# Reordering the softmax and the normalisations of a pipelined graph layer, with TensorE's loop written out

## The edit

It changes the order of the instructions, not what is computed. Exponentials go to a buffer `ex` of their own, beside `sc`, so that the absolute maximum (of use only for the zero-row test) can be taken after the subtraction. VectorE takes the maxima of both tiles first, then the absolute maxima, and normalises both tiles of quad `d` late in the step instead of one at the end of the step before. GpSimd subtracts for both tiles before the second batch norm. ScalarE takes tile 1's exponential ahead of the first copies of k. TensorE's steps are all written out, without a loop. The core of the diff:

```diff
@@ GpSimd, body
+                        if d is not None:
+                            root(d, 0)
...
+                                batch_norm(a, 0)
+                        if a is not None:
+                            pool.wait_ge(bn_applied, a.value(8, 4))
                         if c is not None:
                             shift(c, 0)
-                        if a is not None and not a.before(1):
-                            batch_norm(a, 1)
                         if d is not None:
-                            if a is not None:
-                                pool.wait_ge(bn_applied, a.value(8, 8))
                             root(d, 1)
                         if c is not None:
                             shift(c, 1)
                         if a is not None:
+                            if not a.before(1):
+                                if c is not None:
+                                    pool.wait_ge(shifted, c.value(2, 2))
+                                batch_norm(a, 1)
+                            pool.wait_ge(bn_applied, a.value(8, 8))
                             pool.wait_ge(var1, a.value(1, 1))
                             nc.gpsimd.tensor_tensor(rs1, ve1, minus_half[:, 0:2], ALU.pow).then_inc(root1, 1)
-                        if c is not None:
-                            root(c, 0)
@@ ScalarE, body
+                        if c is not None:
+                            exponential(c, 1)
+                        if b is not None:
                             k_out(b, 0)
                             k_out(b, 1)
                         if c is not None:
                             probs_out(c, 0)
-                            exponential(c, 1)
@@ VectorE, body
                             double_adj(c)
                             add_bias(c, 0)
+                            maxima(c, 0)
                         if b is not None:
                             transposed_low(b, 0)
                             transposed_low(b, 1)
-                        if c is not None:
-                            maxima(c, 0)
                         if d is not None:
                             second_residual(d, 1)
                         if c is not None:
                             add_bias(c, 1)
-                            totals(c, 0)
+                            maxima(c, 1)
+                            nonzero(c, 0)
+                            inverses(c, 0)
                             scale_probs(c, 0)
-                            maxima(c, 1)
-                        if d is not None:
-                            second_norm(d, 1)
+                            nonzero(c, 1)
                         if a is not None:
                             first_layer(a, 0)
                         if c is not None:
-                            totals(c, 1)
+                            inverses(c, 1)
                             scale_probs(c, 1)
-                            o_transposed_low(c, 0)
                         if a is not None:
                             first_layer(a, 1)
                             first_variance(a)
+                        if d is not None:
+                            second_norm(d, 0)
+                            second_norm(d, 1)
+                        if c is not None:
+                            o_transposed_low(c, 0)
+                        if a is not None:
                             first_norm(a)
                         if c is not None:
                             o_transposed_low(c, 1)
                             second_residual(c, 0)
-                            second_norm(c, 0)
@@ TensorE
-                    pipeline(pe, body)
+                    pipeline(pe, body, NQ - 1, NQ - 1)
```

More of the change, by code:

```diff
@@ L719, in graph_layers @@
             sc = part(2, H, N)
+            ex = part(2, H, N)
             pT = part(H // 2, P)
@@ L771, in graph_layers @@
             root2 = sem("root2")
-            shifted = sem("shifted")
             relu_res = sem("relu_res")
@@ L783, in graph_layers @@
             absmax_done = sem("absmax_done")
-            tot_done = sem("tot_done")
             tot_inv = sem("tot_inv")
             inv_done = sem("inv_done")
+            shifted = sem("shifted")
+            tot_done = sem("tot_done")
             probs_scaled = sem("probs_scaled")
@@ L809, in first_batch_norm, with pipeline @@
                 ins.then_inc(bn_applied, 4)
-            def pipeline(eng, body, loop_to=NQ - 1):
+            def pipeline(eng, body, loop_to=NQ - 1, loop_from=3):
                 def step(s):
                     body(*(s + n if s.i is not None or 0 <= s.k + n < NQ else None for n in (1, 0, -1, -2)))
-                steps(eng, step, -1, 3, loop_to, NQ + 1, 4)
+                steps(eng, step, -1, loop_from, loop_to, NQ + 1, 4)
             with nc.Block() as block:
@@ L832, in body @@
                                          ).then_inc(adj_loaded, 16)
-                        if d is not None:
-                            store(d, 1)
                         if a is not None and (a.i is not None or a.k + 1 < NQ):
@@ L837, in body @@
                             load_zx(sp, a + 1)
-                        if c is not None:
-                            store(c, 0)
+                        if d is not None:
+                            store(d, 0)
+                            store(d, 1)
                     pipeline(sp, body, NQ - 5)
@@ L849, in shift @@
                     def shift(q, t):
-                        if q.i is not None or q.k + 2 < NQ:
-                            pool.wait_ge(bn_applied, (q + 2).value(8, 4 * t + 4))
                         pool.wait_ge(max_done, q.value(2, t + 1))
-                        pool.wait_ge(absmax_done, q.value(2, t + 1))
-                        nc.gpsimd.tensor_tensor(sc[:, t, :, :], sc[:, t, :, :],
+                        if not q.before(1):
+                            pool.wait_ge(pT_done, q.value(2, t - 1))
+                        nc.gpsimd.tensor_tensor(ex[:, t, :, :], sc[:, t, :, :],
                                                 mx[:, t, :].unsqueeze(2).to_broadcast([P, H, N]),
@@ L861, in batch_norm @@
                         pool.wait_ge(zx_loaded, q.value(32, 32))
[L862 to L866, removed]
                         for k, op in enumerate((ALU.mult, ALU.add)):
@@ L880, in body @@
                     def body(a, b, c, d):
+                        if d is not None:
+                            root(d, 0)
                         if a is not None:
-                            if not a.before(3):
-                                pool.wait_ge(root2, (a + -3).value(2, 1))
-                            if not a.before(1):
+                            if d is not None:
+                                pool.wait_ge(root2, d.value(2, 1))
+                            elif not a.before(1):
                                 pool.wait_ge(root1, a.value(1))
-                            batch_norm(a, 0)
+                            if a.before(1):
+                                pool.wait_ge(zx_loaded, 32)
+                                first_batch_norm(pool, nc.gpsimd, 0, experts(pool, a, 0))
+                            else:
+                                batch_norm(a, 0)
+                        if a is not None:
+                            pool.wait_ge(bn_applied, a.value(8, 4))
                         if c is not None:
                             shift(c, 0)
-                        if a is not None and not a.before(1):
-                            batch_norm(a, 1)
                         if d is not None:
-                            if a is not None:
-                                pool.wait_ge(bn_applied, a.value(8, 8))
                             root(d, 1)
@@ L940, in exponential @@
                         act.wait_ge(shifted, c.value(2, t + 1))
-                        nc.scalar.activation(sc[:, t, :, :], sc[:, t, :, :], ACT.Exp).then_inc(exp_done, 1)
+                        nc.scalar.activation(ex[:, t, :, :], ex[:, t, :, :], ACT.Exp).then_inc(exp_done, 1)
                     def probs_out(c, t):
@@ L1032, in add_bias @@
                         if not c.before(1):
-                            dve.wait_ge(pT_done, c.value(2, t - 1))
-                            dve.wait_ge(tot_done, c.value(2, t - 1))
+                            dve.wait_ge(shifted, c.value(2, t - 1))
+                            dve.wait_ge(absmax_done, c.value(2, t - 1))
                         nc.vector.scalar_tensor_tensor(out=sc[:, t, :, :], in0=psS.rearrange("p (h m) -> p h m", m=N), scalar=SCALE,
@@ L1041, in maxima, with nonzero, inverses @@
                         dve.wait_ge(biased, c.value(2, t + 1))
+                        nc.vector.tensor_reduce(mx[:, t, :], sc[:, t, :, :], AX.X, ALU.max).then_inc(max_done, 1)
+                    def nonzero(c, t):
                         if not c.before(1):
-                            dve.wait_ge(shifted, c.value(2, t - 1))
```

(12 more changed lines are left out.)

## What the kernel has to compute

```python
y = (out - m) * inv * bn_gamma[top1][:, None, :] + bn_beta[top1][:, None, :]
x = _layernorm(x + relu(y))                                   # first layer
a = jnp.einsum('bhnd,bhmd->bhnm', q, k) * scale + (adj + adj)[:, None]
row_nonzero = jnp.any(a != 0, axis=-1, keepdims=True)
a = jnp.where(row_nonzero, a, -jnp.inf)
p = jax.nn.softmax(a, axis=-1)
p = jnp.where(jnp.isnan(p), 0.0, p)
o = jnp.einsum('bhnm,bhmd->bhnd', p, v)
x = _layernorm(x + o.transpose(0, 2, 1, 3).reshape(B, N, D) @ Wo.T)
```

## Where the time went without the edit

| what | value |
|---|---|
| time, median of 3 | 1448.05 us |
| the profiled execution's own time | 1447.2 us |
| its span | 1445.4 us |
| granted TensorE clock, mean | 0.974 of full speed |
| busy PE, PE's weight loads, DVE, ACT, POOL | 1308.0, 1092.2, 981.7, 700.0, 634.8 us |
| the same, 700 to 1100 us (400 us) | 375.5, 313.4, 301.9, 195.1, 194.4 us |
| granted clock, 700 to 1100 us | 1.00 |
| idle before the transposes of the probabilities (L1191), PE records, whole run, all waits for the scaling on DVE (L1066) | 54.6 us |
| tile subtraction on POOL (L854), exponential on ACT (L941), total on DVE (L1054), scaling on DVE (L1066), one each | 1.9, 1.1, 1.2, 1.2 us |

### Profiler output for the unedited kernel

How to read it: one execution, slowest core, us unless ns; L and a number is a source line. 1 busy time by engine, 2 the same in 40 slices (tenths; PEclk the granted TensorE clock), 3 DMA queues, 4 the chain that set the end, 5 groups by cost and what they waited for, 6 DMA issues and landing times. The chain is left out here.

```text
span 1445.4 us, 31277 instructions
## 1 busy us (share of the span) xinstructions
PE 1308.0 (90%) x9862; PEld 1092.2 (76%) x9863; DVE 981.7 (68%) x1679; ACT 700.0 (48%) x1519; POOL 634.8 (44%) x496
## 2 busy tenths in 40 slices
PE   6769999939999999999999899989998999999995
PEld 6758888728877777777777787878777877777783
DVE  3455555464777777777777777777777777777765
ACT  3436666634544554544444444445544455454441
POOL 0004444456545444444444555555554444444411
PEclk9989999978999999999999999999999999999996
DMA  8934344451111111111111111111111111111100
GB/s 249 298 93 95 87 93 88 91 176 58 39 47 46 54 47 48 46 46 62 59 49 54 49 46 46 47 47 46 47 46 48 49 51 46 48 46 48 45 17 30
DMA packets 69542, 98.58 MB, mean 68 GB/s; under 512 B 24128, under 2 KB 24128, under 8 KB 69440
## 3 DMA queue, kind: packets, MB, share of 16 engines
q1 hardware_dynamic: 69440, 97.04, 22.2%
HBM read 62.94 MB, written 34.08 MB: 67 GB/s over the span
## 5 line engine op out<-in xcount | busy, mean ns | idle before, releaser
L873 POOL TENSOR_TENSOR big<-big 64x512 f32<-64x512 f32 x248 | 348.7, 1406 | 92.8 <-issue 38.5
L941 ACT ACTIVATE big<-big 128x1024 f32<-128x1024 f32 x64 | 67.9, 1060 | 303.5 <-POOL big L854 303.2
L924 ACT ACTIVATE big<-ps 32x256 f32<-32x256 f32 x512 | 191.4, 374 | 36.9 <-PE ps L1139 30.8
L1139 PE MATMUL ps<-xTh,w_h 128*128 128x256 f32 x1024 | 171.0, 289 | 1.8 <-DVE xTl L1018 1.4
L1139 PE MATMUL ps<-xTl,w_h 128*128 128x256 f32 x1024 | 162.0, 280 | 0.0
L1139 PE MATMUL ps<-xTh,w_l 128*128 128x256 f32 x1024 | 161.8, 280 | 0.0
L899 POOL TENSOR_TENSOR big<-big,minus_half 128x2 f32<-128x2 f32 x32 | 22.4, 701 | 315.0 <-DVE big L1006 315.0
L1139 PEld LDWEIGHTS ps<-xTh,w_h 128*128 128x128 f32 x1024 | 138.5, 189 | 16.4 <-issue 11.9
L1168 PE MATMUL ps<-big 128*64 128x256 f32 x1024 | 126.7, 390 | 13.8 <-issue 13.5
L1139 PEld LDWEIGHTS ps<-xTl,w_h 128*128 128x128 f32 x1024 | 138.6, 189 | 0.0
L1139 PEld LDWEIGHTS ps<-xTh,w_l 128*128 128x128 f32 x1024 | 138.5, 188 | 0.0
(11 more groups left out here) (148 smaller groups left out, 2625.6 us busy)
## 6 DMA issues: line engine op xcount, KB each, us to landing
big<-in_x SPq DMA_DIRECT2D x64, 512.0 KB, 5.3
z_scratch<-zs SPq DMA_DIRECT2D x132, 128.0 KB, 2.2
big<-z_scratch SPq DMA_DIRECT2D x32, 512.0 KB, 4.2
out<-big SPq DMA_DIRECT2D x64, 256.0 KB, 2.1
z_sums<-in_expert_w SPq DMA_DIRECT2D x16, 256.0 KB, 4.3
zs<-in_adjT SPq DMA_DIRECT2D x32, 64.0 KB, 4.1
big<-in_adj SPq DMA_DIRECT2D x32, 64.0 KB, 2.0
big<-in_wqT SPq DMA_DIRECT2D x1, 1024.0 KB, 5.6
```

Of the source, the lines that this page charges most:

```text
L873: nc.gpsimd.tensor_tensor(zt, zt, tab[rows, k, ds(e[g], 1), :].rearrange("p a d -> p (a d)"), op).then_inc(bn_applied, 1)
L924: ins = nc.scalar.activation(kz[b.slot(2)][rows, c_, :, j * N:(j + 1) * N], ring(RING_K[c_])[rows, 0:2 * P].rearrange("p (g n) -> p g n", ...
L941: nc.scalar.activation(sc[:, t, :, :], sc[:, t, :, :], ACT.Exp).then_inc(exp_done, 1)
L1139: ins = pe.matmul(dst, lhs(c_), rhs(c_), start=(n == 0), stop=(n == 3 * C - 1))
```

## Measured

The edit saved 5.1% of the run time.

The kernel after takes 1375.72 us, the median of 4 runs (1374.01 to 1376.53); its ratio to the kernel before is 0.9486, with a 95% interval of 0.9464 to 0.9509. The profiled execution took 1376.53 us, and its span is 1374.4 us, 71.0 us less than before.

What follows compares the result with a forecast made beforehand. The prediction took TensorE to bound the second program: a step 2.2 us shorter over the loop's 28 steps is 62 us, and 1448 less 62 gives 1386 us, between 1370 and 1410.

Steps and rivals of the forecast that it cites:

- the wait for tile 1's scaling: TensorE's second program: in a 34.21 us step, tile 1's probability transposes wait 2.37 us for VectorE's scaling; without it 31.84 us.
- the second subtraction moves up: GpSimd: tile 1's subtraction starts some 2.6 us after tile 0's, not 9.4; about 3 to 4 us credited at its scaling.
- a turn of TensorE's loop: TensorE's second program: each turn stops 2.61 us against the usual 0.36; worth little by itself, would show once the wait goes.
- the pauses of 0.36 us: TensorE's second program: these pauses stay, since the steps already written out have them too.
- A step of 31.9 us: TensorE's second program: a step takes about 31.9 us, 2.2 us less, which over the loop's 28 steps is 62 us.
- the steps outside the loop: The few steps outside the loop's 28 were left as they are, with no gain counted.
- The way it might have ended slower: VectorE's fuller first half or the early exponential holds projections or tile 0's chain some 3 us a step: about 1470 us; slower 0.04.
- tile 0's chain: First batch norm, subtraction, exponential, not shortened: tile 0's scaling ends at 908.47 us, just when its transposes start; the next limit.

## Review

### Why the prediction was right, and where its sum was short

**The main cause.** The kernel became faster, 1375.72 against 1450.26 us in the same rounds, since GpSimd no longer puts a batch norm between the two subtractions of the softmax, and VectorE has the maxima of both tiles ready early enough for that. With the second batch norm put back between them (and ScalarE's exponential where it was), all else as after, the kernel took 1436.70 us, and a step of the pipeline 33.93 instead of 32.00 us. With ScalarE's order alone put back the step stayed at 32.00 us. So, with all else as after, GpSimd's order is worth some 54 of the 63.57 us that the 28 steps of the loop gained: 54.28 us with ScalarE's order put back too, 54.18 us (950.14 less 895.96) between the two runs that differ in GpSimd's order alone. TensorE's written-out program gives 4.07 us by itself in the old order. The 5.22 us left (955.36 less 950.14) are what VectorE's order, the second buffer and the late normalisations change while the batch norm still lies in between. These shares hold for this order of the parts only: taken out of the kernel after, the written-out program is worth 10.32 us.

By the trace of before, GpSimd's order could not have gained that without VectorE's. In the kernel before VectorE takes tile 1's maximum (line 1045) and absolute maximum (line 1046) behind tile 0's scaling, and tile 1's subtraction waits for both. In the step whose second subtraction starts at 911.65 us:

```profile
908.38 1.21 DVE L1045 TENSOR_REDUCE big<-big 128x16 f32<-128x1024 f32 x1
...
909.51 1.21 DVE L1046 TENSOR_REDUCE big<-big 128x16 f32<-128x1024 f32 x1
...
911.73 2.12 DVE L1090 TENSOR_SCALAR big<-big 128x512 f32<-128x512 f32 x1 [1.01 <-POOL big L878]
...
913.59 1.06 ACT L941 ACTIVATE big<-big 128x1024 f32<-128x1024 f32 x1 [2.15 <-POOL big L854]
...
915.36 1.19 DVE L1054 TENSOR_REDUCE big<-big 128x16 f32<-128x1024 f32 x1
```

The absolute maximum ends at 910.72 us, 0.93 us ahead of the subtraction; in the loop's steps it is 0.93 to 1.04 us. With VectorE's order and the single buffer as before, the exponential could thus have ended at most 0.93 us earlier, at 913.72 us, and tile 1's total, which starts at 915.36 us, at most 1.6 us earlier. The transposes wait 2.28 us in this step, and VectorE itself has only 1.01 us of idle time to give between tile 0's scaling and tile 1's total. These are estimates from the rows, as no run put VectorE's maxima or the single buffer back. So it is shown that the batch norm in between costs the 54 us once VectorE is early; that VectorE's early maxima are needed too is read from the trace of before.

**That TensorE bounds, and that the wait for tile 1's scaling is what it loses.** Right. Ahead of the change a step was 34.21 us with a wait of 2.37 us. After it TensorE is busy 895.65 of 895.86 us in the loop's stretch.

**That the second subtraction moves up to some 2.6 us behind the first, and that 3 to 4 us of this reach tile 1's scaling.** Right in size: it starts 2.37 us behind, and the scaling of tile 1 moved from 9.84 to 5.65 us behind that of tile 0, by 4.19 us. That is more than the wait needed, and 2.15 us of slack are left ahead of tile 1's transposes where the step was read. The cause that was given is only a part of it: the prediction put the old distance down to the second batch norm alone, and left out that tile 1's maxima on VectorE ended only 0.93 us before the subtraction, so that they had to move up as well.

**That a turn of TensorE's loop is worth little as long as the wait is there, and would show without it.** Right. Written out alone, the loop gave 4.07 us over six turns; put back into the kernel after, it cost 10.32 us, 1.7 us a turn, and 1386.62 us in all. The two parts of the change overlap: TensorE either stops at the turn or waits for VectorE a little later, and a step with both pays little more than for one of them. Hidden was not quite the word, since 0.7 us of each turn was paid even before, and the 1.7 us are less than the 2.25 us by which the one turn that was read stood over the usual pause.

**That the pauses of 0.36 us stay.** Right: they are there after, at the same places.

**A step of 31.9 us, 62 us over the loop's 28 steps.** Measured: 32.00 us and 63.57 us. The steps before were 34.27 us on the mean rather than the 34.21 us that was read from one. The 2.2 us a step that the sum used is a little less than 34.21 less 31.9, which is 2.31 us and would have made 65 us; the measured 2.27 us lies between.

**That the steps outside the loop stay as they are.** This is the term that was mis-sized. It stood at zero and measured 7.43 us. The step ahead of the loop had the same wait (2.64 us in the trace of before, with a granted clock of 0.68 on the mean in the 5.35 us behind it) and lost it: 35.97 to 31.87 us. At the end, where no projections are left, the transposes of the two tiles lie 4.99 us apart instead of 8.56 us, 3.57 us of the 5.78 us gained there; most of the rest lies behind them, 15.89 instead of 18.22 us, where the granted clock was 0.93 instead of 0.69 on the mean. ScalarE's order has a part in this: with it alone put back, the two lay 7.04 us apart, and 3.57 us in all were lost again from step 31 on. With 2.45 us lost at the start, where the first program's time differs by as much from one profiled execution to another, this makes 71.0 us of span, against 62 us forecast. The time lay 10.3 us below the 1386 us forecast; the last 1 to 2 us are within the spread of the runs.

**The way it might have ended slower: VectorE's fuller first half, or the exponential ahead of the k copies, holding the projections by 3 us a step.** It did not happen. The transposed input is ready 0.99 us before the projections need it, and with the normalisations put back early it is ready just in time at the same step (31.93 us), with 1377.59 us in all. Nor did the early exponential cost anything in the loop: with it put back the 28 steps took 895.96 against 895.86 us.

**That tile 0's chain is the next limit.** It is near, as was said, but not reached. Its scaling ends at 908.57 us and its transposes start at 908.72 us, without idle time before them, and this slack is 0.14 to 0.16 us in each of the loop's steps. TensorE's own work fills the step.

### What to carry to other kernels

When the busiest engine waits for a chain over several engines, look for the link in which an engine does other work between two pieces of that chain; here such work on an engine that is busy about half of the time cost 54 of the 64 us. Then look at what else the link waits for and how long before it that was ready: here the maxima were ready 0.93 us before, and had to move up with it. Two stops of the same engine in one pipeline step did not add up here, so take the parts of a change in the order in which they release each other, and count the steps ahead of and behind the loop, where less work hides a chain, by themselves.

### What the runs showed of the hardware that was not expected

**A stop of TensorE was often followed by a lower clock.** With the batch norm back between the subtractions and its expert numbers loaded behind the wait, each of the loop's 28 steps had a stop of 2.81 to 2.92 us by TensorE's product records. In the 5.35 us behind 16 of them the granted clock was 0.68 to 0.73 on the mean, between full speed and the lower of its two levels, 1.2 GHz; behind the other 12 it was 1.00. Behind one of the 16, four products of 512 columns took 2.05 instead of 1.18 us, and its step took 36.60 us, against 35.13 us for the step ahead of it, whose stop was as long but without the fall. Over the whole stretch the clock was 0.97, where the same order with stops of 1.47 to 1.67 us had 1.00.

The length of the stop does not decide alone: in the kernel before, turns of the loop with stops of 2.88 and 2.24 us were followed by 0.68 and 0.70, and one of 2.19 us by 1.00. The DMA engines do not tell the cases apart either (0.64 of their time behind the one stop, 0.60 behind the other). What decides it was not tried. The page "TensorE: Matmul & The Clock Gate" of the Trainium skill, section "What's actually happening", says that the default state is throttled and that activity releases the throttle. By that, this trace agrees in part: 0.68 to 0.73 behind 16 of the stops, 1.00 behind 12 of them and while the engine was kept busy.

**Register loads behind a semaphore wait held GpSimd up by 1.2 us.** The first instruction of the batch norm came 1.44 us after the subtraction when the loads of two expert numbers stood behind the wait, and 0.24 us after it when they stood ahead. On a chain that TensorE waits for, the kernel took 1494.79 us in the first case and 1436.70 us in the second, the lower clock behind the longer stops included. The kernel after has the loads behind its wait too (1.46 us), where GpSimd has time for them.

**A turn of TensorE's loop stopped its weight loads for 1.32 to 2.74 us** with the loop put back into the kernel after, and for up to 3.31 us in the kernel before, against 0.36 us at the same place in other steps. The page "Advanced Engine Details and Errata" of the Trainium skill, section "Control Flow Timing", gives about 108 ns for a compare-and-branch. The longest stop in the kernel after with its loop is some 2.4 us over the usual pause, so by an estimate from that figure one branch would be a small part of it. What the rest is was not tried.
